# Weight halves made contiguous, a new order of the first loads, and the rotation's difference and sum moved to GpSimd

### What does this kernel compute?

```python
def _apply_rope(x):                      # cos, sin of position times frequency
    xr = x.reshape(B, H, T, D // 2, 2)
    x0, x1 = (xr[..., 0], xr[..., 1])
    out = jnp.stack([x0 * cos - x1 * sin, x0 * sin + x1 * cos], axis=-1)
    return out.reshape(B, H, T, D)

q = (x @ Wq).reshape(B, T, H, D).transpose(0, 2, 1, 3)      # x: layer norm of the input
k = (x @ Wk).reshape(B, T, H, D).transpose(0, 2, 1, 3)
v = (x @ Wv).reshape(B, T, H, D).transpose(0, 2, 1, 3)
q = _apply_rope(q)
k = _apply_rope(k)
...
scores = jnp.einsum('bhtd,bhsd->bhts', q, k_full) * scale
scores = jnp.where(mask[None, None], scores, -jnp.inf)
attn = jax.nn.softmax(scores, axis=-1)
out = jnp.einsum('bhts,bhsd->bhtd', attn, v_full)
```

### What does the change do?

It does seven things.

- The three attention weights are laid out in HBM with each half contiguous, and in SBUF half by half. Q's weights keep the place that they share with the output weights.
- The column means are formed and taken off by quarters of 256 columns.
- The first loads come in another order (OPENING), and so do the first projections in `reckon`; several of its assumed durations change.
- Tiles 2 and 3 of each later group of four also wait for the first K projection of the tile two before them. The statistics rows and the mask wait for tile 0 to land, and the early cosine and sine tables of tiles 1 to 3 come after the tile before theirs in the order.
- The list of statistics blocks is written anew.
- The difference and the sum of each rotated pair go from VectorE to GpSimd, which then issues the pair's two stores; the products (tmp) get two buffers, the buffers of partial sums (NPT) go from three to two.
- The first memsets go from GpSimd to VectorE.

```diff
-NPT = 3
+NPT = 2
...
-OPENING = [("WL", 0, 0), ("XL", 0), ("WL", 2, 0), ("XQ", 0), ("WL", 1, 0), ("XL", 1), ("XL", 2), ("XL", 3), ("WL", 0, 1), ("WL", 2, 1),
-           ("LL",), ("WL", 1, 1)]
+OPENING = [("WL", 0, 0), ("XL", 0), ("WL", 1, 0), ("XL", 1), ("WL", 0, 1), ("WL", 2, 0), ("XQ", 0), ("WL", 1, 1),
+           ("XL", 2), ("XL", 3), ("WL", 2, 1), ("LL",)]
 
 SEGS = [(c, j) for c in range(len(CHAINS)) for j in range(CHAINS[c][2], CHAINS[c][3])]
 SEGN = {x: n for n, x in enumerate(SEGS)}
 
-STATS = [4 * t for t in range(4)] + [m for m in range(16) if m % 4] + [4 * t for i_ in QORDER[1:] for t in range(4 * i_, 4 * i_ + 4)] + [m for m in range(16, 64) if m % 4]
+STATS = [0, 4, 8, 12, 1, 2, 3, 5, 6, 7, 9, 10, 11, 13, 14, 15]
+STATS += [4 * t for i_ in QORDER[1:] for t in range(4 * i_, 4 * i_ + 4)] + [m for m in range(16, 64) if m % 4]
...
-    return {"LK": 1, "LV": 1, "CM": 4, "RB": 1, "RBQ": 1, "KP": 4, "QP": 4, "VP": 4, "OP": 4, "N": 1, "TR": 1, "LG": 1, "RK": 1}[item[0]]
+    return {"LK": 1, "LV": 1, "CM": 2, "RB": 1, "RBQ": 1, "KP": 4, "QP": 4, "VP": 4, "OP": 4, "N": 1, "TR": 1, "LG": 1, "RK": 1}[item[0]]
...
-        put(("XL", a), "POOL", 1100, (done("KP", a - NXB, 3, 1), 200), (done("VP", a - NXB, 3, 1), 200), (OPENING[-1], 0))
-        put(("load", "XL", a), "DMA", 7000, (("XL", a), 1000))
+        put(("XL", a), "POOL", 1100, (done("KP", a - NXB, 3, 1), 200), (done("VP", a - NXB, 3, 1), 200), (OPENING[-1], 0), *([(done("KP", a - 2, 0, 1), 200)] if a % NXB > 1 else []))
...
-        put(("XS", m), "SP", 60, *([(("XS", STATS[n - 1]), 0)] if n else []), *([(("ST", STATS[n - 2]), 100)] if n >= 2 else []))
+        put(("XS", m), "SP", 60, *([(("load", "XL", 0), 2000)] if n == 0 else []), *([(("XS", STATS[n - 1]), 0)] if n else []), *([(("ST", STATS[n - 2]), 100)] if n >= 2 else []))
...
-        put(("CL", a), "SP", 120, *([(("KE", a - NXB, 3, 1), 100)] if a >= NXB else []))
+        put(("CL", a), "SP", 120, *([(("KE", a - NXB, 3, 1), 100)] if a >= NXB else [(("load", "XL", a - 1), 2000)] if a else []))
...
-        for w in (0, 2, 1):
-            fill("CM", (w, hf), 8 * MM, ("CE", w, hf), "DVE", 4450, (("load", "WL", w, hf), 2000))
+        for w in (0, 1, 2):
+            for n in (2 * hf, 2 * hf + 1):
+                fill("CM", (w, n), 4 * MM, ("CE", w, n), "DVE", 2300, (("load", "WL", w, hf), 2000))
 
     def kq(a, g):
         for s in range(2):
-            fill("KP", (a, g, s), 8 * MM, ("KE", a, g, s), "DVE", 1450 if s == 0 else 2350,
-                 (("load", "XL", a), 2000), (("CE", 0, g // 2), 150), (("load", "CL", a), 2000),
+            fill("KP", (a, g, s), 8 * MM, ("KE", a, g, s), "DVE", 1450,
+                 (("load", "XL", a), 2000), (("CE", 0, g), 150), (("load", "CL", a), 2000),
                  *([(("RBE", a), 0)] if a >= NRAW else []))
-        put(("KS", a, g), "POOL", 1500, (("KE", a, g, 1), 100))
...
-        put(("QS", i, g), "POOL", 1500, (("QE", i, g, 1), 100))
+            fill("QP", (i, g, s), 8 * MM, ("QE", i, g, s), "DVE", 1450,
...
+    for g in (0, 1):
+        kq(0, g)
+    vv(0, 0)
+    for g in (0, 1):
+        kq(1, g)
+    vv(1, 0)
     rq(0)
-    rb(0), rb(1)
-    kq(0, 0)
-    qq(0, 0)
-    vv(0, 0)
-    kq(1, 0)
-    vv(1, 0)
-    rb(2), rb(3)
+    for g in (0, 1):
+        qq(0, g)
+    for g in (2, 3):
+        for a in (0, 1):
+            kq(a, g)
+    for a in (0, 1):
+        vv(a, 1)
+    for a in (2, 3):
+        rb(a)
     for a in (2, 3):
         kq(a, 0)
         vv(a, 0)
-    for a in range(4):
+    for a in (2, 3):
         kq(a, 1)
-    qq(0, 1)
+    for g in (2, 3):
+        qq(0, g)
     latents()
-    for a in range(4):
+    for a in (2, 3):
         kq(a, 2)
-    qq(0, 2)
-    for a in range(4):
+    for a in (2, 3):
         vv(a, 1)
-    for a in range(4):
+    for a in (2, 3):
         kq(a, 3)
-    qq(0, 3)
     for i in QORDER[1:]:
         rq(i)
         for g in range(4):
@@ -513,17 +522,17 @@
 
 SEMS = (
 
-    "ld_c ld_l ld_w00 ld_w01 ld_w10 ld_w11 ld_w20 ld_w21 ld_wo ld_q0 ld_q1 ld_q2 ld_q3 ld_q4 ld_xq ld_tq ld_pt0 ld_pt1 ld_pt2 st_pt0 st_pt1 st_pt2 ld_s0 ld_s1 ld_r0 ld_r1 "
+    "ld_c ld_m ld_l ld_w00 ld_w01 ld_w10 ld_w11 ld_w20 ld_w21 ld_wo ld_q0 ld_q1 ld_q2 ld_q3 ld_q4 ld_xq ld_tq ld_pt0 ld_pt1 ld_pt2 st_pt0 st_pt1 st_pt2 ld_s0 ld_s1 ld_r0 ld_r1 "
...
+    wv = inp("wv", [2, 128, NCH * 512])
     wo = inp("wo", [128, NCH * DM])
     wlk = inp("wlk", [64, DM])
     wlv = inp("wlv", [64, DM])
@@ -684,11 +693,11 @@
     mask_sb = sb("mask_sb", [128, 4, 128], BF16)
     lk_sb = sb("lk_sb", [128, NPAIR, 32], BF16)
     lv_sb = sb("lv_sb", [128, NPAIR, 2, 65], BF16)
-    wk_sb = sb("wk_sb", [128, NCH, DM], BF16)
-    wx_sb = sb("wx_sb", [128, NCH, DM], BF16)
-    wv_sb = sb("wv_sb", [128, NCH, DM], BF16)
-    wq_sb = wx_sb
-    wo_sb = wx_sb
+    wk_sb = sb("wk_sb", [128, 2, NCH, 512], BF16)
+    wq_at = place[0]
+    wq_sb = sb("wq_sb", [128, 2, NCH, 512], BF16)
+    wo_sb = sb("wo_sb", [128, NCH, DM], BF16, at=wq_at)
+    wv_sb = sb("wv_sb", [128, 2, NCH, 512], BF16)
...
-    tmp = sb("tmp", [128, 4, TT], BF16)
+    tmp = sb("tmp", [128, 2, 4, TT], BF16)
...
-            sp.dma_start(out=mask_sb[:, :, :], in_=masks[:, :, :]).then_inc(S["ld_c"], 16)
             for x in order["SP"]:
                 kind = x[0]
                 if kind == "XS":
                     m = x[1]
                     n = STATN[m]
+                    if n == 0:
+                        sp.wait_ge(S["ld_x0"], 16)
+                        sp.dma_start(out=mask_sb[:, :, :], in_=masks[:, :, :]).then_inc(S["ld_m"], 16)
                     if n >= 2:
                         sp.wait_ge(S["d_stat"], nth["ST", STATS[n - 2]])
                     sp.dma_start(out=xs[:, n % 2, :], in_=xr[128 * m:128 * (m + 1), :]).then_inc(S[f"ld_s{n % 2}"], 16)
@@ -843,15 +854,6 @@
...
-            g.memset(mean_b[:, :], 1.0 / DM).then_inc(S["g_ms"], 1)
-            g.memset(lk_sb[:, :, :], 0.0).then_inc(S["g_ms"], 1)
-            g.memset(lv_sb[:, :, :, :], 0.0).then_inc(S["g_ms"], 1)
-            g.memset(vsb[:, :, :, :, :], 1.0)
-            g.memset(offs[:, 0:1], 0.0)
-            g.memset(cnts[:, 0, :], 0.0)
-            for n in range(4):
-                m = g.memset(bases[:, 0, n:n + 1], 1024.0 * n)
-            m.then_inc(S["g_ms"], 2)
...
+                            if a % NXB > 1:
+                                g.wait_ge(S["p_k"], nth["KP", a - 2, 0, 1])
                         g.dma_start(out=xb[:, a % NXB, :, :].rearrange("p c t -> p (c t)"), in_=xt[a, :, :]).then_inc(S[f"ld_x{a % NXB}"], 16)
...
-                        g.dma_start(out=dst[:, :, 512 * hf:512 * (hf + 1)],
-                                    in_=src[:, :].rearrange("p (c n) -> p c n", c=NCH)[:, :, 512 * hf:512 * (hf + 1)]).then_inc(S[f"ld_w{w}{hf}"], 16)
+                        g.dma_start(out=dst[:, hf, :, :].rearrange("p c n -> p (c n)"), in_=src[hf, :, :]).then_inc(S[f"ld_w{w}{hf}"], 16)
...
+                        if n >= 2:
+                            g.wait_ge(S[f"st_k{n % 2}"], 32 * (n // 2))
+                        g.tensor_tensor(rot_sb[:, n % 2, 0, :], tmp[:, n % 2, 0, :], tmp[:, n % 2, 1, :], ALU.subtract)
+                        g.tensor_tensor(rot_sb[:, n % 2, 1, :], tmp[:, n % 2, 2, :], tmp[:, n % 2, 3, :], ALU.add).then_inc(S["g_rot"], 1)
+                        g.wait_ge(S["g_rot"], n + 1)
                         rows = dst[256 * x[2]:256 * (x[2] + 1), :].rearrange("(j s i) t -> s j i t", j=4, s=2)
                         for s in range(2):
                             g.dma_start(out=rows[s], in_=rot_sb[:, n % 2, s, :]).then_inc(S[f"st_k{n % 2}"], 16)
...
                     for kc in chunk:
-                        m = pe.matmul(fbank(x), mean_b[:, :], src[:, kc, 512 * hf:512 * (hf + 1)], start=kc == 0, stop=kc == 7)
+                        m = pe.matmul(fbank(x)[:, 0:256], mean_b[:, :], src[:, q // 2, kc, 256 * (q % 2):256 * (q % 2 + 1)], start=kc == 0, stop=kc == 7)
...
                     if piece == 0:
-                        pe.wait_ge(S["d_cm"], nth["CE", 0, gq // 2])
+                        pe.wait_ge(S["d_cm"], nth["CE", 0, gq])
                         pe.wait_ge(S[f"ld_x{a % NXB}"], 16 * (a // NXB + 1))
                     for kc in chunk:
-                        m = pe.matmul(fbank(x), wk_sb[:, kc, 256 * gq + 128 * s:256 * gq + 128 * (s + 1)], xb[:, a % NXB, kc, :],
+                        m = pe.matmul(fbank(x), wk_sb[:, gq // 2, kc, 256 * (gq % 2) + 128 * s:256 * (gq % 2) + 128 * (s + 1)], xb[:, a % NXB, kc, :],
                                       start=kc == 0, stop=kc == 7)
...
-                        pe.wait_ge(S["d_cm"], nth["CE", 1, hf])
+                        pe.wait_ge(S["d_cm"], max(nth["CE", 1, 2 * hf], nth["CE", 1, 2 * hf + 1]))
...
-            v.wait_ge(S["ld_c"], 48)
-            v.wait_ge(S["g_ms"], 5)
+            v.memset(mean_b[:, :], 1.0 / DM).then_inc(S["d_ms"], 1)
+            v.memset(vsb[:, :, :, :, :], 1.0).then_inc(S["d_ms"], 1)
```

(102 more changed lines are left out.)

### What does the profiler show before the change?

How to read it: one execution, slowest core, us unless ns; L and a number is a source line. 1 busy time by engine, 2 the same in 40 slices (tenths; PEclk the granted TensorE clock), 3 DMA queues, 4 the chain that set the end, 5 groups by cost and what they waited for, 6 DMA issues and landing times. The chain is left out here.

```text
span 2448.4 us, 83519 instructions; the slowest of 8 cores (2384.6 to 2448.4 us)
## 1 busy us (share of the span) xinstructions
PE 2109.1 (86%) x36516; PEld 1429.8 (58%) x36524; DVE 1169.1 (48%) x2086; ACT 1566.0 (64%) x1950; POOL 368.3 (15%) x526
## 2 busy tenths in 40 slices
PE   3589688999898999899999898479899999999970
PEld 1234244445444555445455445269899999999970
DVE  4577456434224454234454442554535544534636
ACT  0037257999797999898889789025455555556540
POOL 2211101110201010110010110133111111111105
PEclk8799899999899999999999999679999999999995
DMA  9965957664446335566344454268788888889879
GB/s 172 181 209 164 225 165 219 188 164 148 136 128 162 108 113 163 172 151 167 111 129 145 156 126 109 91 133 171 134 139 140 147 145 139 137 141 155 137 254 311
DMA packets 162774, 384.93 MB, mean 157 GB/s; under 512 B 33776, under 2 KB 51568, under 8 KB 159728
## 3 DMA queue, kind: packets, MB, share of 16 engines
q0 software_dynamic: 72704, 193.76, 40.8%
q1 hardware_dynamic: 89712, 185.84, 25.2%
HBM read 431.63 MB, written 77.96 MB: 208 GB/s over the span
## 5 line engine op out<-in xcount | busy, mean ns | idle before, releaser
L1305 ACT ACTIVATE prob<-ps 128x1024 bf16<-128x1024 f32 (+3 forms) x1024 | 826.3, 878 | 147.9 <-PE ps L1099 110.3
L1123 PEld LDWEIGHTS ps<-vseg,prob 64*128 64x128 bf16 x17408 | 405.6, 95 | 213.0 <-issue 57.5
L1123 PE MATMUL ps<-vseg,prob 64*128 64x65 bf16 x17408 | 476.7, 192 | 59.3 <-issue 27.6
L1099 PE MATMUL ps<-qsl,kseg 64*128 64x512 bf16 (+3 forms) x2560 | 450.2, 354 | 23.4 <-ACT prob L1305 13.6
L1644 DVE TENSOR_TENSOR hid<-hid,ps 128x1024 bf16<-128x1024 bf16 x256 | 312.6, 1221 | 320.8 <-ACT hid L1327 320.8
L1327 ACT ACTIVATE hid<-ps 128x1024 bf16<-128x1024 f32 x256 | 262.2, 1024 | 272.1 <-PE ps L1227 272.1
L1051 PE MATMUL ps<-xb,wk_sb 128*128 128x512 bf16 x1024 | 284.4, 395 | 18.6 <-DMA xb<-xt 5.0
L1221 PE MATMUL ps<-xtm,ring 128*128 128x0 bf16 x4096 | 274.7, 221 | 22.8 <-DVE xtm L1626 12.8
L1099 PEld LDWEIGHTS ps<-qsl,kseg 64*128 64x128 bf16 x2560 | 126.0, 94 | 287.7 <-issue 203.0
L1071 PE MATMUL ps<-wv_sb,xb 128*128 128x512 bf16 x1024 | 279.8, 391 | 14.8 <-DVE rot_sb L1418 9.0
L1305 ACT ACTIVATE prob<-ps,rate 128x1024 bf16<-128x1024 f32 (+1 forms) x256 | 261.9, 1091 | 26.5 <-PE ps L1099 16.7
(11 more groups left out here) (167 smaller groups left out, 1454.4 us busy)
## 6 DMA issues: line engine op xcount, KB each, us to landing
ring<-wuvy POOLq DMA_DIRECT2D x192, 512.0 KB, 6.4
vseg<-v_scr SPq DMA_DIRECT2D x160, 260.0 KB, 4.1
kseg<-k_scr SPq DMA_DIRECT2D x160, 256.0 KB, 3.2
xs<-xr SPq DMA_DIRECT2D x64, 512.0 KB, 5.7
v_scr<-vsb POOLq DMA_DIRECT2D x32, 520.0 KB, 5.0
xb<-xt POOLq DMA_DIRECT2D x16, 1024.0 KB, 15.4
k_scr<-rot_sb POOLq DMA_DIRECT2D x128, 128.0 KB, 4.9
x<-xr SPq DMA_DIRECT2D x16, 512.0 KB, 4.2
```

What stands on the lines that cost most here:

```text
L1099: m = pe.matmul(pS[h][:, hd, cols(u)], kseg[64 * hd:64 * (hd + 1), s % NKV, k0:k0 + 128], qsl[64 * hd:64 * (hd + 1), c % NQS, cols(u)])
L1123: m = pe.matmul(pA[:, hd, 65 * qb:65 * (qb + 1)], prob[part[hd], slot, h, hd, 128 * qb:128 * (qb + 1)], vseg[part[hd], s % NKV, (kb + h) % ...
L1305: a.activation(out, pS[h][:, :, cols(u)], AF.Exp, scale=scale).then_inc(S["a_exp"], 1)
```

### How long did it take before?

| What | us |
|---|---|
| Time before, median of 3 runs (lowest to highest) | 2453.15 (2445.18 to 2453.36) |
| The profiled execution's own time | 2451.45 |
| Its span, on the slowest core | 2448.4 |
| PE busy | 2109.1 (86%) |
| ACT busy | 1566.0 (64%) |
| DVE busy | 1169.1 (48%) |
| POOL busy | 368.3 (15%) |

### Faster or slower?

Faster: a run takes 1.1% less time than it did.

The changed kernel takes 2425.89 us as the median of 12 runs, where the kernel before takes 2452.3 us in its 12 runs beside them: the ratio is 0.9893, with a 95% interval of 0.9863 to 0.9923, or 26 us less. In the profiled execution core 7 is the slowest in both, with a span of 2448.4 us before and 2429.2 us after.

What follows compares the result with a forecast made beforehand. The prediction took TensorE as the bound in steady attention, busy 381.9 of 400 us. Gains of 9, 2, 15 and 5 us summed to 31 us, less 1 us given back, for 2423 us, range 2398 to 2448 us.

Steps and rivals of the forecast that it cites:

- The main mechanism: TensorE bounds steady attention, so TensorE time recovered in the opening should move the end nearly one for one.
- the sum of 30 us: Whole kernel: gains summing to 31 us, less 1 us given back.
- The first landing 9 us earlier: Opening: first load lands 9 us earlier, without GpSimd's 3.6 us memset before it or statistics rows sharing the DMA engines.
- Centring the weights by quarters, 2 us: Opening: centring a quarter of the weights and not a half starts the first projections 2 us sooner.
- K's second half loaded fifth, so that 15 of 20 us of idle around 105 us are filled: Opening: second half of K's weights loaded fifth, not ninth, fills 15 of TensorE's 20 us idle around 105 us.
- VectorE relieved, 5 us: Rotation of K and Q: VectorE sheds two 0.42 us operations from each of 80 pairs, 68 us, worth 5 us.
- What gives time back, 1 us: Later third and fourth tiles, GpSimd's longer turn (about 1 us an operation) and smaller partial buffer cost 1 us.
- The case for a slower kernel: Attention's start: late last two tiles and GpSimd's arithmetic delay it 15 us, giving 2470 us; chance of slower 0.07.
- The new list of statistics blocks: Statistics: the rewritten list gives nothing, as its order is that of the old one.

### Why the time was right, and which of its steps were not

**The main cause.** The gain comes from the order in which weights and token tiles are first loaded, with the projections ordered to match. With those two orders alone put back, and all else as changed, the kernel took 2448.93 us, a ratio to the kernel before of 0.9997 (0.9968 to 1.0026) in place of 0.9893 (0.9863 to 0.9923): all of the gain went. The new order takes out a pause of attention. Before, ScalarE on core 7 had no exponential from 273.9 to 325.8 us, because the scores that came next needed all of Q's second half, and the last of it was projected only between 283 and 296 us. Of the 37.0 us that TensorE idled between 183 and 400 us, 27.8 lay between 260 and 340. In the changed kernel Q's first query tile is projected in full by 122 us, attention runs through, and those 80 us have 2.8 us of idle time. With the old orders put back the pause is there again (262.0 to 308.0 us), with 23.0 us of idle time. The earlier loads also let TensorE do more of the projections before attention takes hold: on core 7, 369 of their matmuls by 183 us instead of 308, and 54.1 us of idle time in the first 122 us instead of 67.3. By 400 us the core had done 137.2 us of exponentials where it had done 105.9 before.

The second cause is the contiguous halves: with the old layout of the weights in HBM alone put back the kernel took 2441.77 us, ratio 0.9962 (0.9931 to 0.9994). These two losses add up to 1.7% where the gain is 1.1%. The excess is hardly more than its error of some 0.5%, but the losses should not be read as shares of a sum.

**The time.** 2423 us was forecast and 2425.89 us measured, inside the range. The main mechanism held in its outline: idle time of TensorE taken out early reached the end of attention, whose last exponential on core 7 ends at 1516.8 us instead of 1532.8. That the sum of 30 us came so near the 26 us measured is in good part luck. The opening up to 122 us was to give 26 us and gave 13.2 us of idle time, and the pause between 260 and 340 us, where most of the rest was found, was in no term. Nor did it go over one for one: core 7 was 31 us of exponentials ahead at 400 us and ended attention 16 us earlier.

**The first landing 9 us earlier.** Under-sized: TensorE's first work on core 7 moved from 29.3 to 14.5 us, 14.8 us. Of its two reasons one showed no effect. The removed memsets were real, since GpSimd issues the first load at 1.3 us instead of 5.8 us. Keeping the statistics rows away from the first loads was not: with that hold removed alone, the first column means still started at 13.5 us on the slowest core (14.0 on core 7) and the kernel took 2420.3 us, ratio 0.989 (0.9849 to 0.9932). The prediction gave the layout no term, and with the old one they started at 18.7 us on the slowest core and at 17.8 on core 7. Memsets and layout make 4.5 and 3.3 us on core 7, and what gave the other 7 us stays open. Whether the hold helps when the layout is the old one was not tried. A landing that is 14.8 us earlier is also not worth 14.8 us: with the old order of loads and projections put back the first weights landed as early (14.2 us on core 7), and the whole gain was gone.

**Centring the weights by quarters, 2 us.** About right: from the start of the column means to the first projection there were 8.1 us before and 5.3 us after, of which 1.8 us are a wait for the tile.

**K's second half loaded fifth, so that 15 of 20 us of idle around 105 us are filled.** This step failed. Between 90 and 122 us the idle time went from 20.1 to 14.1 us only. The wait for the second half of K's weights (14.87 us at 105.8 us) moved to the second half of Q's, which now comes eleventh, and stands at 106.6 us with 13.35 us. What the step missed is the pause of attention between 274 and 326 us. It had no term, and in the stretch around it, from 260 to 340 us, TensorE's idle time fell from 27.8 to 2.8 us.

**VectorE relieved, 5 us.** Not shown. GpSimd's rotation alone in the kernel before gave 2459.06 us, ratio 1.0018 (0.9992 to 1.0045). Taken out of the changed kernel it gave 0.9924, in either of two orders of the instructions, against 0.9893, a difference of 0.3% with an error of 0.4%: not separated from nothing, and the 5 us are not excluded. The step said that VectorE sheds 68 us; it lost 16 us of busy time, as the mask products took 40 us more and the memsets came to it. In these rows of the changed kernel, first GpSimd's and then VectorE's timeline, three mask products that take 0.29 us each when undisturbed take 2.6 us, about as long as GpSimd's two operations beside them (at 220 us), while a product of the rotation beside another such operation (at 30 us) keeps its 0.68 us:

```profile
29.83 1.15 POOL L907 TENSOR_TENSOR rot_sb<-tmp 128x512 bf16<-128x512 bf16 x1
...
220.37 1.14 POOL L906 TENSOR_TENSOR rot_sb<-tmp 128x512 bf16<-128x512 bf16 x1 [9.10 <-DVE tmp L1429]
221.48 1.19 POOL L907 TENSOR_TENSOR rot_sb<-tmp 128x512 bf16<-128x512 bf16 x1
```

```profile
30.04 0.68 DVE L1426 TENSOR_TENSOR tmp<-ps,ctb 128x512 bf16<-128x512 f32 x1
...
220.20 2.62 DVE L1447 TENSOR_TENSOR prob<-prob,mask_sb 128x256 bf16<-128x256 bf16 x3
```

The Trainium skill, SBUF — State Buffer, section Who interferes with whom, says that a VectorE instruction with two inputs in SBUF contends with a GpSimd instruction that reads SBUF, and that one with at most one input there does not, outside the modes that use both ports. By that rule, the trace agrees on both sides: the mask product has both inputs in SBUF and rises to 1.29 us at most, while the rotation's products, with one input in PSUM, keep their 0.68 us.

**What gives time back, 1 us.** GpSimd's operation was put at 1 us and takes 1.15 us. The case for a slower kernel was that the last two of the four tiles come late and attention starts 15 us later. The first exponential on core 7 did move from 152.1 to 159.2 us, and in the mean of the cores the first mask product came 10 us later, but that was outweighed by the pause that went. That the late tiles are what moved it was not tried by itself. A give-back that the prediction had not is the wait of 10.7 us at 49.5 us, where VectorE stands before late statistics rows; with the hold on these rows removed it was still 6.65 us on the same core. The new list of statistics blocks was rightly given nothing, being the same list.

**Left open.** The order of the loads and the order of the projections were only put back together, so their parts are not known; nor was the new order tried alone in the kernel before. Where most of the time goes that the old layout costs is open too: by 400 us that kernel has done only 4 us less of exponentials on core 7 than the changed one, and it has no pause. The centring by quarters, the moved memsets and the smaller number of partial buffers were not undone one by one.

### What carries over to other kernels?

When an opening is bound by loads, order them by how much work each one unlocks with what has already landed, rather than by getting one of everything; undo the order alone to see its worth. Ask also which piece of early work the later stage will need in full, and when: here it was Q's second half, and its lateness cost a pause of 52 us long after the opening. Read the gain where the two kinds of work compete, by the progress of the later stage in windows of equal length, and not at the first wait that went away. Before moving elementwise work to GpSimd, list the VectorE operations that read two tiles in SBUF at that time, and charge them for the time that GpSimd takes.

### What did the runs show of the hardware?

- GpSimd's difference or sum of two bf16 tiles of 128 x 512 took 1.15 us, and VectorE's 0.42 us: 2.7 times as long. The Trainium skill, GPSIMD Engine Reference, section Key points, has VectorE structurally about twice as fast for elementwise work. By that rule, the trace agrees in direction, with a wider gap for bf16 here.
- Mask products of 0.24 to 0.29 us on VectorE took up to 1.29 us in the changed kernel, and up to 2.65 us in the one with GpSimd's rotation alone. With the new opening and the rotation on VectorE their maximum was 0.296 us.
- A half of the weights in contiguous rows landed in a median of 13.8 us (K, V and Q together, core 7), the same half in rows of 2 KB in 17.3 us with the same order, and in 21.5 us in the kernel before, with other loads beside it. GpSimd issues the load of such rows in 0.9 to 1.1 us, and of contiguous ones in 0.5 to 0.7 us.
- Between 183 and 400 us core 7 was granted a clock of 0.92 before and 0.86 in the profiled execution after, and its matmuls for K's projection took 263 and 305 ns (39.17 us for 149, 39.07 us for 128).
- The DMA engines' share in the first 60 us was 0.97 after and 0.94 before. Moving a load forward there moved another back: the wait at 105.8 us (14.87 us, for K's weights) gave way to one at 106.6 us (13.35 us, for Q's).
